# A field-attention recommender in one kernel: 64x64 tiles for the first layer's products with the values, and a new order around scores, exponentials and low part

**Profile.** The page is one execution under the profiler, slowest core; times in us unless marked ns, Lnnn a source line. Parts: engine busy times, 40 slices in busy tenths (PEclk is TensorE's granted clock), DMA queues, the critical chain, the costliest instruction groups (busy, mean ns, idle before and its releaser), DMA issues.

```text
span 1260.3 us, 58004 instructions
## 1 busy us (share of the span) xinstructions
PE 1198.9 (95%) x24799; PEld 1083.5 (86%) x24799; DVE 896.6 (71%) x1565; ACT 875.5 (69%) x1459; POOL 377.1 (30%) x424
## 2 busy tenths in 40 slices
PE   5689999999999999999999999999999999999975
PEld 4688888998898898899888889889988988988974
DVE  3466777777777777777777777777777777777754
ACT  4567677677677777767767777777776777777743
POOL 6433232233233233223323323322332332331000
PEclk9899999999999999999999999999999999999988
DMA  3121121121112112112211211211211121121110
GB/s 79 48 59 47 46 58 42 48 56 50 46 50 57 41 48 58 42 50 54 52 44 50 56 40 50 58 42 48 56 48 48 50 56 42 48 58 37 28 24 10
DMA packets 42683, 60.61 MB, mean 48 GB/s; under 512 B 18432, under 2 KB 20120, under 8 KB 42652
## 3 DMA queue, kind: packets, MB, share of 16 engines
q1 hardware_dynamic: 30364, 34.96, 11.8%
q0 software_dynamic: 12288, 25.19, 7.0%
HBM read 26.53 MB, written 0.01 MB: 21 GB/s over the span
## 4 chain that ended last, share of the span: by engine, by line
PE 90%; DVE 3%; DMA 2%; SPq 2%; issue 2%; ACT 1%; ACTq 0%; DVEq 0%
PE keys_ps L425 33%; PE values_ps L445 18%; PE out_ps L367 15%; PE scores_ps L381 12%; PE values_ps L405 3%; PE out_ps L460 3%; PE out_ps L399 2%; DMA blocks<-probsT 2%; SPq L291 2%; PE values_ps L417 2%; DVE probsT L758 1%; DVE probs L751 0%; DVE row_sum L747 0%; DMA b_sb<-in_L_rec_b_dram 0%; DVE low L739 0%
## 5 line engine op out<-in xcount | busy, mean ns | idle before, releaser
L322 POOL DMA_INDIRECT rows<-in_L_rec_emb_table_dram,ids_now x384 | 366.7, 955 | 718.3 <-PE out_ps L460 617.9
L615 ACT COPY keys<-keys_ps 128x768 f32<-128x768 f32 x384 | 307.8, 801 | 237.7 <-PE keys_ps L425 236.1
L445 PE MATMUL values_ps<-wv_sb,input 128*128 128x128 f32 x2048 | 283.7, 282 | 0.0
L445 PEld LDWEIGHTS values_ps<-wv_sb,input 128*128 128x128 f32 x2048 | 257.4, 192 | 21.4 <-ACT values L591 21.4
L425 PE MATMUL keys_ps<-high,mT_high 128*128 128x384 f32 x768 | 234.5, 387 | 5.6 <-DVE low L739 5.6
L367 PE MATMUL out_ps<-blocks,values 128*64 128x96 f32 x4096 | 200.0, 250 | 34.5 <-DMA blocks<-probsT 33.2
L367 PEld LDWEIGHTS out_ps<-blocks,values 128*64 128x64 f32 x4096 | 178.4, 138 | 61.1 <-issue 54.1
L709 DVE TENSOR_REDUCE row_max<-scores_ps 128x16 f32<-128x384 f32 x192 | 107.1, 558 | 142.0 <-PE scores_ps L381 141.9
L425 PE MATMUL keys_ps<-high,mT_low 128*128 128x384 f32 x768 | 197.4, 339 | 0.0
L425 PE MATMUL keys_ps<-low,mT_high 128*128 128x384 f32 x768 | 197.3, 339 | 0.0
L739 DVE TENSOR_TENSOR low<-input,high 128x768 fp32r<-128x768 f32 x192 | 182.0, 948 | 3.4 <-ACT high L582 3.4
(11 more groups left out here) (88 smaller groups left out, 923.9 us busy)
## 6 DMA issues: line engine op xcount, KB each, us to landing
blocks<-probsT SPq DMA_DIRECT2D x512, 64.0 KB
rows<-in_L_rec_emb_table_dram,ids_now POOLq DMA_INDIRECT x384, 2.5
w_sb<-in_L_rec_W_dram SPq DMA_DIRECT2D x1, 384.0 KB
x_int<-in_r_x_dram SPq DMA_DIRECT2D x1, 192.0 KB, 2.4
wq_sb<-in_L_rec_Wq_dram SPq DMA_DIRECT2D x1, 192.0 KB
wk_sb<-in_L_rec_Wk_dram SPq DMA_DIRECT2D x1, 192.0 KB
wv_sb<-in_L_rec_Wv_dram SPq DMA_DIRECT2D x1, 192.0 KB
cst<-consts_dram SPq DMA_DIRECT2D x1, 145.5 KB, 3.0
```

What stands on the lines that cost most here:

```text
L322: nc.gpsimd.indirect_dma_start(out=rows[:, s * GPS + k, :], out_offset=None, in_=emb_table, in_offset=bass.IndirectOffsetOnAxis(ap=ids_now ...
L445: last = nc.tensor.matmul(values_ps[:, (jt % TV) * E:(jt % TV + 1) * E], inputs[lay][:, p, jt * QB:(jt + 1) * QB, :].rearrange("p b f -> p ...
L615: nc.scalar.copy(keys[:, h, :, :].rearrange("p b f -> p (b f)").rearrange("p (c n) -> p c n", c=2), keys_ps[:, h, :, 0:HALF]).then_inc(key ...
```

**Timings so far.**

- measured, median of three: 1263.96 us
- profiled execution, its own time: 1262.25 us
- its span in the trace: 1260.3 us
- TensorE matmul busy: 1198.9 us, 95%
- VectorE busy: 896.6 us, 71%
- ScalarE busy: 875.5 us, 69%
- granted TensorE clock, mean: 0.99 of full speed
- ScalarE copy of one half's keys: 801 ns, 384 times
- ScalarE copy of half of the values: 583 ns, 256 times
- VectorE low part: 948 ns, 192 times

**Computes.**

```python
e = emb_table[x + offsets]                       # (2048, 24, 128)
att = e
for l in range(3):
    Q, K, V = (att @ W[l]).reshape(B, F, H, dh)  # W = Wq, Wk, Wv; H = 2, dh = 64
    scores = einsum('bfhd,bghd->bhfg', Q, K)
    probs = softmax(scores)
    att = einsum('bhfg,bghd->bfhd', probs, V).reshape(B, F, E) + att
att_out = att.reshape(B, F * E) @ final_w
h = relu(relu(d @ W1 + b1) @ W2 + b2)            # d = e as (B, F * E)
y = sigmoid(att_out + sigmoid(h @ W3 + b3))
```

**Patch.** For layer 0 a product of probabilities and values uses two diagonal blocks (K = 64) instead of four (K = 128) and 48 columns instead of 96; there are twice as many matmuls, in four 64x64 tiles, the two row halves in different banks of the output. The addition that follows is cut in two instructions, one for each bank. TensorE makes layer 0's product behind the scores and no longer ahead of them. ScalarE exponentiates ahead of the first copy of the keys, and VectorE makes the low part of the next step behind the division (or the marks) of this one. 96 semaphore increments are put ahead of TensorE's program. The code for halves is in the kernel before too, unused.

```diff
-    HALVES = ()
-    PAGE_FILL = 0
+    HALVES = (0,)
+    PAGE_FILL = 96
 ...
             def step(i, k):                      # TensorE
-                if lay != LASTL and there(i3, k3):
+
+                if k % L == 1 and there(i3, k3):
                     out_product(i3, k3)
                 if there(i1, k1):
                     scores(i1, k1)
 ...
+                if k % L == 2 and there(i3, k3):
+                    out_product(i3, k3)
                 if there(i, k):
                     pe.wait_ge(low_done[lay], count(i, k))
                     keys_product(i, k, 0)
 ...
+                if there(i1, k1):                # ScalarE
+                    exponentials(i1, k1)
                 if there(i, k):
                     copy_keys(i, k, 0)
                 for n, s in enumerate(turns(i, k)):
                     copy_rows(i, s, n)
-                if there(i1, k1):
-                    exponentials(i1, k1)
 ...
-                if there(i2, k2):                # VectorE
-                    low_part(i2, k2)
                 if there(i1, k1):
                     if at(k1)[0] == LASTL:
                         add_marks(i1, k1)
                     else:
                         norm(i1, k1)
+                if there(i2, k2):
+                    low_part(i2, k2)
```

**Outcome.** Change in run time: -0.28%.

The changed kernel takes 1259.63 us, the median of 20 runs (1258.75 to 1261.98), against 1263.78 us for the kernel before in 20 runs of its own. The ratio is 0.9972, with a 95% interval of 0.9964 to 0.9981: 0.28% less time, a small gain that is clear of noise. Its profiled execution has a span of 1256.9 us, against 1260.3 us.

A forecast was written before the change was run, and what follows sets the result against it. The prediction took TensorE to bound the kernel between 220 and 1180 us. From 1264 us it took 38 for tiles, added 19 for the values wait and 3 for VectorE, took 10 at the ends: 1238 us, range 1212 to 1262.

The forecast's parts named there:

- the ends: At both ends of the kernel, the earlier blocks and the scores before the product give back about 10 us of waits.
- TensorE binds: Between 220 and 1180 us TensorE is the bound, busy 951.60 of 960.00 us, so savings off it are worth almost nothing.
- The four tiles stream together: In layer 0's values products, 64x64 tiles take 0.95 us instead of 1.54 us, saving 38 us over 64 products.
- TensorE waits 0.3 us for ScalarE's copy of the values: With the exponential first, the values' copy ends about 0.3 us later and TensorE waits, 64 times, costing 19 us.
- The earlier exponential is worth almost nothing in the loop: Between 220 and 1180 us, most of the earlier exponential and division gains almost nothing; whole idle time there is 8.4 us.
- the late low part costs about 3 us: On VectorE, the halved addition and later low part are mostly hidden by its 29% idle time; 3 us allowed.
- The product behind the scores: Scores before the product, with the earlier blocks, give back about 10 us of waits at both ends of the kernel.
- The strongest way to the other side: Row groups don't load and stream at once: nothing saved, waits added, kernel near 1285 us; chance of slower 0.10.

**Why the prediction was wrong.**

The forecast was 1238 us, 26 us less than before; the kernel came to 1259.63 us against 1263.78 us, 4 us less. The direction was right, and the range of 1212 to 1262 us held the time, but the gain was far too large.

The main cause of the small outcome: the 64x64 tiles take 21 us off the time, not 38 us (with them put back to 128x64 and the rest kept, 1281.04 us), and what was changed with them costs nearly as much. The increments, which keep the grown loop's code in place, cost 6 us: added alone to the kernel before they gave 1269.14 us against 1262.82 us. The early exponential with the late low part costs 10 us: with both put back, and the tiles, the increments and TensorE's order kept, the kernel took 1249.55 us.

The sum set against the runs: the tiles -38 us, measured -21 us; the exponential and the low part together +22 us, measured +10 us; the ends -10 us and the increments nothing, where the increments alone cost 6 us and the difference of all leaves about +1 us for the ends and TensorE's order together. So the term of the tiles was mis-sized by 17 us, and the ends and the increments by 17 us more; 12 us that the pair cost less than forecast hid a part of it. The shares depend on each other, as the tiles give their 21 us only with the product behind the scores.

Point by point:

- **TensorE binds.** Right for the kernel before: TensorE was busy 951.60 of 960.00 us, and of its 33.2 us of waits for the blocks only 6.2 us lay in that stretch. With layer 0's product behind the scores a shorter product shortened the turn by its full amount, 37.67 to 36.89 us, 0.78 us for two products. With the old order it did not (see the product behind the scores).
- **The four tiles stream together, 0.95 us instead of 1.54 us, 38 us in all.** This is the step that failed most: the mechanism was right, the size of the term off. The saving is 0.39 us a product and not 0.59 us, whether the records' length is taken (1.54 us before, 1.15 us after) or the time to the start of what follows (1.47 and 1.08 us); in 64 products that is 25 us, and 21 us were measured. The error was to take the scores' 0.89 us nearly as they stand for tiles of twice the columns of weights. The weight loads of the new product span 1.05 us, those of the scores 0.75 us; that the loads set the pace is likely, but no run shows it. The Trainium skill, "TensorEngine Tiling (Array Packing)", section "Key Properties", has it that different tiles can load weights and multiply in parallel; the trace agrees, with 64 records in 1.08 us, 17 ns each, where one record alone lasts 221 ns.
- **TensorE waits 0.3 us for ScalarE's copy of the values, once per three steps, 19 us.** The mechanism was right, and the page of the kernel after puts 18.3 us of idle time down to this wait. ScalarE stands idle 1.02 us for the difference, the latter half of it with the keys ready beside it. From start to start the second values product comes 2.47 us behind the first instead of 1.96 us, 0.51 us more. What it costs the turn is less: against the kernel with the exponential and the low part in their old places a turn is 36.89 - 36.42 = 0.47 us longer, with two such waits in it. One thing that goes the other way is that the scores behind layer 1's product take 0.82 us instead of some 0.96 us (medians).
- **The earlier exponential is worth almost nothing in the loop, and the late low part costs about 3 us.** This step failed too: the two were priced apart. With the low part late and the exponential where it was, the kernel took 1315.14 us, and TensorE waited 70.7 us for the low part. The low part, put behind the division, hangs on the exponential. With the exponential late, the late low part costs 66 us (1315.14 against 1249.55 us), and the early exponential gives 55 us of them back. What the early exponential costs with the low part in its old place was not run. The idle share of VectorE, 29%, said nothing of this, because what counts is what its next instruction waits for.
- **The product behind the scores.** The forecast gave it a share in 10 us at the ends alone. This failed: it is what makes the tiles pay. With tiles and increments in the old order the kernel took 1273.82 us with a turn of 37.10 us, no less than the 1269.14 us and 37.05 us of the increments alone, and TensorE waited 21.7 us for the blocks between 220 and 1180 us, where the kernel before waited 6.2 us; with the product behind the scores it took 1249.55 us and had no such wait in that stretch. The small wait of the kernel before did not say that the blocks had time to spare for a shorter product. What the new order of TensorE is worth with the old tiles was not run.
- **The increments.** They were left out of the sum. They put the first matmul 10.8 us later and cost 6 us of the total, and without them the changed kernel took 1529.39 us, with 252 more packets of code fetched, nine of 16.4 KB in every turn.
- **The ends give back 10 us.** Right in part. Outside the 25 turns between the 8th and the 58th marks' product the profiled executions spent 333.5 us before, 341.1 us with the increments alone and 335.4 us in the changed kernel: 5.6 us come back, and the increments take more than that. The waits for the blocks outside the stretch from 220 to 1180 us did shrink, from 27.0 to 6.9 us at most, but those for the low part grew from 5.6 to 13.8 us, and the first marks' product comes at 89.44 us instead of 78.81 us.
- **The strongest way to the other side**, tiles that don't stream at once, did not come about. Its time was not added up right either: with no saving, 19 us for the values and 64 times 0.3 us for the low part, less 10 us at the ends, it comes to about 1292 us and not 1285 us.

What stays open is why the scores behind layer 1's product take from 0.95 to 0.99 us (medians) in the kernels with the late exponential and the early low part, in the kernel before and with the increments alone in one of the two halves only, and 0.82 us in the kernels with the early one, with either tiles. It is worth about 0.15 us each time and no run isolated it.

**What to carry to other kernels.**

An engine's order is a set of bets on when its inputs arrive, and a shorter product that stands right behind a transfer can turn into a wait, unless it is moved back in the order. Two moves that hang on each other, here the low part behind the division and the exponential ahead of the copies, have to be priced as a pair, and then against leaving both. When a change adds instructions to a long loop, look at the code packets on the page: their number says whether the loop still stays in place. A filler ahead of it costs time too, most of its own run time where its engine starts the kernel's chain (6 of 10.8 us here).

**What the runs showed of the hardware that was not expected.**

- A loop of TensorE that grew by 64 matmuls and their 64 weight loads a turn, as records, went from 25 code packets in the whole run to 279, nine for each return, and from 37 us to 46 us a turn, at a granted clock of 0.93 instead of 1.00; 96 instructions ahead of it took all of that away (27 packets, 37.10 us).
- 96 semaphore increments took TensorE at least 10.8 us, 0.11 us each.
- Products in four 64x64 tiles of 48 columns follow each other 17 ns apart, those in four 128x32 tiles of 48 columns 13 ns apart (0.82 us for 64, from 614.53 us in the kernel before to the next product at 615.35 us).
